# A fused block (depthwise convolution, then 16 experts) on one core: left-over tokens placed ahead of the last image, a hand-written order for the drain of the image loop, and the last image combined and stored in halves

## The chip, the cores and the metric

The kernel runs on 1 core of one Trainium2 chip. The metric is the device time of one execution in microseconds (us), lower is better; it is compared as a median over runs of both kernels. The engines are called as the profile calls them: PE (TensorE matmul; PEld its weight loads), DVE (VectorE), ACT (ScalarE), POOL (GpSimd) and SP (SyncE, which here only issues transfers; its rows appear as SPq).

## The reference

Sixteen images of 128 channels and 28 x 28 pixels (784) go through two residual branches. `x = x + conv(LN(x))`, where LN is over channels and conv is a 3 x 3 depthwise convolution, a scale and ReLU, a pruning (a channel of an image whose maximum is under 4.0 becomes zero), a 1 x 1 convolution (128 x 128), a scale and ReLU and a second pruning at 0.001. Then each pixel is a token of 128 numbers, and

```python
gate_logits = einsum('bsd,de->bse', LN(t), wg)          # 16 experts
top_vals, top_idx = top_k(gate_logits, 2); top_w = softmax(top_vals)
for e in range(16):
    h = silu(x @ w0[e]) * (x @ w1[e])                   # 128 -> 256
    out = out + dense_w[..., e:e+1] * (h @ wo[e])       # 256 -> 128
t = t + out
```

so each of the 12,544 tokens adds the weighted results of its two best experts.

## The kernel before

There are three stages.

**The image loop.** `over_images` runs steps 0 to 19; step `s` does the layer norm of image `s`, the convolution of image `s-1`, the pruning, the 1 x 1 convolution and the token logits of image `s-2`, and the placing of the tokens of image `s-3`. Six tiles of 128 tokens of each image make a "round"; the last 16 pixels of all 16 images are collected in `left` and make two tiles of their own, round 16, placed last. A round goes through `tokens` (PE), `token_squares` (ACT), `token_rstd`, `choose`, `one_hot` (DVE), `positions` (PE) and `place`, `find_slots`, `fill_rows` (DVE), `token_rows` (ACT); then POOL's `send` writes each tile twice, once for each of the two experts, into a buffer `sent` in device memory, ordered by expert: 12 indirect transfers for a round, 4 for the left-over tokens. Steps 16 to 19 are the drain: fewer and fewer images are in flight.

**The table.** After the last round PE counts tokens per expert, DVE works out which 128-token units each expert step reads (`table`), and 16 pads are written.

**The expert steps.** 16 half steps (128 tokens) and 98 pair steps (256 tokens). SP loads a step's rows from `sent` (`load`), PE transposes and multiplies, ACT and DVE do the gate, ACT scales, and POOL writes the results to `result`, one indirect transfer for 128 tokens (212 in all). The half steps need only rounds 0 to 13 in `sent`; the first pair step waits for every send. A pair step is loaded into one of 8 slots, and only once the results of the previous user of that slot have landed. Alongside, for images 0 to 11, SP fetches the two results of each token, DVE adds them, PE transposes them and DVE adds them to the image (`sum_results`, `early_back`, `add_early`), and SP stores it. After the last step this is done for images 12 to 15 and the left-over tokens: the tail.

Each engine runs its instructions in the order of the program and waits on semaphores; no scheduler reorders them.

Of the kernel before, what the change touches and what calls it, by code (L numbers as in the profile page):

```python
# [19 lines left out]
P = 128  # L20
# [23 lines left out]

ROW = P + 2
# [10 lines left out]
WARM = 24  # L56

# [4 lines left out]
def block_kernel(nc, x, dw_w, dw_b, g1, b1, m1, v1, pw_w, pw_b, g2, b2, m2, v2, wg, w0, w1, wo, out):  # L62
    with ExitStack() as ctx:
# [53 lines left out]
        sq2 = sb("sq2", [P, TPI, P])  # L117
        ls = sb("ls", [P, 6, TPI])
        lg = sb("lg", [P, TPI, EXPERTS])
        top8 = sb("top8", [P, TPI, 8])  # L120
        idx8 = sb("idx8", [P, TPI, 8], U32)
        idxf = sb("idxf", [P, TPI, TOP])
        gate = sb("gate", [P, 4, TPI])
        hot = sb("hot", [P, TPI, TOP, EXPERTS])
        hotm = sb("hotm", [P, TPI, EXPERTS], BF16)
        used = sb("used", [P, BATCH + 2, EXPERTS], BF16)
        usedn = sb("usedn", [P, EXPERTS])
        pos = sb("pos", [P, TPI, EXPERTS])
        hotpos = sb("hotpos", [P, TPI, TOP, EXPERTS])
        slotf = sb("slotf", [P, TPI, TOP])  # L130
# [34 lines left out]
        w32, x32 = sb("w32", [P, 2, 2 * HIDDEN]), sb("x32", [P, 2, P])  # L165
# [24 lines left out]
        def buffers(r, p):  # L190

            return (rest_rows, rest_slot) if isinstance(r, int) and r == BATCH else (rows[:, p, :, :, :], slot[:, p, :, :])

        def tile_of(t):
            return tokP[:, t // 3, t % 3, :]
# [4 lines left out]
        late_T = [pair[1], pair[2]]  # L200
# [20 lines left out]
            sem(s) for s in ("choose_step", "place_step", "gate_step", "used_step", "pos_read", "used_done")]  # L221
        sending, choosing = sem("sending"), sem("choosing")
# [12 lines left out]
        y_in = sems("y_in", 2)  # L235
# [39 lines left out]
        def round_at(s, p, d, loop):  # L275

            if not loop and not 0 <= s - d <= BATCH:
                return None
            return s - d, (p - d) % 2, RTILES if not loop and s - d == BATCH else TPI
# [56 lines left out]
        def _(sp):  # L336
# [49 lines left out]
            def fetch(b, to):  # L386
                if b >= 2:
                    sp.wait_ge(ysum_done, b - 1)
                for k in range(TOP):
                    sp.dma_start(to[:, b % 2, k, :, :], result[k * TOKENS + b * (TPI * P):k * TOKENS + (b + 1) * (TPI * P), :]  # L390
                                 .rearrange("(p t) d -> p t d", p=P)).then_inc(y_in[b % 2], 16)
# [5 lines left out]
            def load_step(s, row):  # L397
# [3 lines left out]
                for b in range(EARLY):  # L401
                    if n == fetched_at(b):
                        fetch(b, yin_early)
# [7 lines left out]
            fetch(EARLY, yin_early)  # L411
# [4 lines left out]
            for b in range(EARLY + 1, BATCH):  # L416
                fetch(b, yin_early if b == EARLY + 1 else yin_late)
            for b in range(EARLY):
                if fetched_at(b) + 9 >= PAIRS + LAG:
                    store(b, TPI * P)  # L420
            store(EARLY, TPI * P)
            sp.wait_ge(rest_added, 1)
            for b in range(EARLY + 1, BATCH):
                store(b, PIXELS)
            sp.wait_ge(stored, 16 * BATCH)
# [3 lines left out]
        def _(pool):  # L429
# [46 lines left out]
            def send(r, k, tiles):  # L476
                pool.wait_ge(rows_done, r + 1)
# [3 lines left out]
                for t in range(tiles):  # L481
                    for c in range(TOP):
                        if isinstance(r, int) and r == BATCH:
                            k = t
# [8 lines left out]
            over_images(pool, step)  # L493

# [10 lines left out]
        def _(act):  # L505
# [48 lines left out]
            def token_squares(r, p, n):  # L554

                act.wait_ge(tok_done, r + 1)
                for t in range(n):
                    ins = a.activation(sq2[:, t, :], tile_of(t)[:, 0:P], ACT.Square, scale=P ** -0.5,  # L558
                                       accum_out=ls[:, 0, t:t + 1])
                ins.then_inc(sq2_done, 1)  # L560
                act.wait_ge(sq2_done, r + 1)
                a.activation(ls[:, 1, 0:n], ls[:, 0, 0:n], ACT.Ln, bias=eps[:, 1:2]).then_inc(ln2_step, 1)
                act.wait_ge(ln2_step, r + 1)
                a.activation(ls[:, 2, 0:n], ls[:, 1, 0:n], ACT.Exp, scale=-0.5).then_inc(rs20_done, 1)

            def token_rows(r, p, n, loop):

                act.wait_ge(lg_done, r + 1)
                if loop or 2 <= r < BATCH:
                    act.wait_ge(sent_done[p], (r - p) * (8 * TOP * TPI))  # L570
                to = buffers(r, p)[0]
                for t in range(n):
                    ins = a.activation(to[:, t, 0, 0:P], tile_of(t)[:, 0:P], ACT.Copy, scale=ls[:, 5, t:t + 1])
# [8 lines left out]
            def gate_exp(r, p, n):  # L582
                act.wait_ge(gap_done, r + 1)
                a.activation(gate[:, 1, 0:n], gate[:, 0, 0:n], ACT.Exp).then_inc(exp_done, 1)
# [3 lines left out]
            def step(s, p, loop):  # L588
# [8 lines left out]
                if not loop and s == BATCH + 2:  # L597
                    act.wait_ge(x1_kept, BATCH)
                    a.copy(left[:, :, :], xres[:, :, TPI * P:]).then_inc(x1_kept, 1)
# [16 lines left out]


# [40 lines left out]
        def _(dve):  # L658
# [110 lines left out]
            def token_rstd(r, p, n):  # L769
                dve.wait_ge(rs20_done, r + 1)  # L770
                link = chain(dve, choose_step, CHOOSE, r)
                rstd = ls[:, 5, 0:n]
                link(refine(link, ls[:, 0, 0:n], EPS, ls[:, 2, 0:n], ls[:, 3, 0:n], ls[:, 4, 0:n], rstd))
                m = min(n, TPI // 2)
                v.tensor_tensor(lg[:, 0:n, :].rearrange("p (b t) e -> p b t e", t=m), tokP[:, 0:n // m, 0:m, P:],
# [3 lines left out]
            def choose(r, p, n):  # L779
# [4 lines left out]
                for t in range(n):  # L784
                    ins = v.max(top8[:, t, :], lg[:, t, :])
                link(ins)
                v.tensor_tensor(gate[:, 0, 0:n], top8[:, 0:n, 1], top8[:, 0:n, 0], ALU.subtract).then_inc(gap_done, 1)
                for t in range(n):
                    ins = v.max_index(idx8[:, t, :], top8[:, t, :], lg[:, t, :])
                link(ins)  # L790
                v.tensor_copy(idxf[:, 0:n, :], idx8[:, 0:n, 0:TOP]).then_inc(choose_step, 1)

            def one_hot(r, p, n, k):

                dve.wait_ge(choose_step, r * CHOOSE + (6 + k))
                if k == 0:
                    v.tensor_tensor(hot[:, 0:n, :, :].rearrange("p t k e -> p (t k) e"),
                                    iota_e[:, :].unsqueeze(1).to_broadcast([P, n * TOP, EXPERTS]),
                                    idxf[:, 0:n, :].rearrange("p t k -> p (t k)").unsqueeze(2)
                                    .to_broadcast([P, n * TOP, EXPERTS]), ALU.is_equal).then_inc(choose_step, 1)  # L800
                else:
                    v.tensor_tensor(hotm[:, 0:n, :], hot[:, 0:n, 0, :], hot[:, 0:n, 1, :], ALU.add).then_inc(hot_done, 1)

            def place(r, p, n):


                dve.wait_ge(exp_done, r + 1)
                v.tensor_scalar(gate[:, 2, 0:n], gate[:, 1, 0:n], 1.0, None, ALU.add).then_inc(gate_step, 1)
                dve.wait_ge(hot_done, r + 1)
                v.tensor_reduce(usedn[:, :], hotm[:, 0:n, :].rearrange("p t e -> p e t"), axis=AX.X, op=ALU.add  # L810
                                ).then_inc(used_step, 1)
                dve.wait_ge(gate_step, r * 2 + 1)
                v.reciprocal(gate[:, 3, 0:n], gate[:, 2, 0:n]).then_inc(gate_step, 1)
# [4 lines left out]
                v.tensor_tensor(pos[:, 0:n, :], posP[:, 0:n, :],  # L818
                                base_e[:, :].unsqueeze(1).to_broadcast([P, n, EXPERTS]), ALU.add).then_inc(pos_read, 1)

            def fill_rows(r, p, n, loop):

                if loop or 2 <= r < BATCH:
                    dve.wait_ge(sent_done[p], (r - p) * (8 * TOP * TPI))
                first = r * TPI
# [3 lines left out]
                v.tensor_copy(to[:, 0:n, 0, P], gate[:, 3, 0:n])  # L829
                v.tensor_tensor(to[:, 0:n, 1, P], gate[:, 3, 0:n], gate[:, 1, 0:n], ALU.mult)  # L830
                v.tensor_copy(to[:, 0:n, :, P + 1].bitcast(I32), at)

            def find_slots(r, p, n, k):

                if k == 0:
                    dve.wait_ge(pos_read, r + 1)
                    for c in range(TOP):
                        ins = v.tensor_tensor(hotpos[:, 0:n, c, :], hot[:, 0:n, c, :], pos[:, 0:n, :], ALU.mult)
# [447 lines left out]
```

## Time and profile before

| | |
|---|---|
| median of 3 runs | 612.15 us (611.9 to 613.49) |
| profiled execution: its time / its span | 612.09 us / 610.4 us |
| busy: PE, DVE, ACT, POOL | 544.4, 449.9, 366.6, 417.4 us |
| mean granted clock of PE | 0.947 |

The span runs from the first to the last instruction. POOL's 417.4 us leave out a pause of 0.3 us behind each of its transfers. Times below are us from the start of the span.

### The profile page before, as it was taken

To read this page: it belongs to the slowest core of one execution; us is meant where nothing else is said; L and a number is where in the kernel's file an instruction comes from. 1 tells how busy PE (TensorE), PEld (TensorE's weight loads), DVE (VectorE), ACT (ScalarE), POOL (GpSimd) and SP (SyncE) were. 2 spreads that over 40 slices of the span, in tenths; PEclk is the share of its full clock that TensorE was granted. 3 is DMA by queue.
4 is the path that set the end of the run, shared out by engine and by line. 5 is a ranking of instruction groups with operands and counts; after the bars stand their busy time and mean duration, and the time that the engine had idled before them with its cause. 6 is when DMAs were issued, how large, how long until landed. Compare 5 with 4: busy or idle time off the path is not lost.

```text
span 610.4 us, 12372 instructions
## 1 busy us (share of the span) xinstructions
PE 544.4 (89%) x3813; PEld 459.5 (75%) x3813; DVE 449.9 (74%) x1348; ACT 366.6 (60%) x1020; POOL 417.4 (68%) x433
## 2 busy tenths in 40 slices
PE   7999999999999998432999999999999999999923
PEld 6666666666666666321799999999999999999912
DVE  3569999999999999957456666677677767777724
ACT  2246666566666665532267777776777777777710
POOL 4005777777777777777775677777777777777750
PEclk8999999999999999875799999999999999999975
DMA  8879411111111111115632333555555555455438
GB/s 166 195 201 350 150 53 54 53 52 52 52 52 52 52 52 49 52 49 106 139 93 80 98 103 101 159 179 162 163 179 177 163 179 175 133 167 183 166 116 284
DMA packets 54419, 76.98 MB, mean 126 GB/s; under 512 B 13152, under 2 KB 38624, under 8 KB 54368
## 3 DMA queue, kind: packets, MB, share of 16 engines
q1 hardware_dynamic: 37616, 48.74, 28.3%
q0 software_dynamic: 13056, 26.97, 13.4%
q10 hardware_dynamic: 3696, 0.64, 0.9%
q8 instruction: 26, 0.43, 0.3%
q14 instruction: 25, 0.20, 0.1%
HBM read 39.75 MB, written 36.56 MB: 125 GB/s over the span
## 4 chain that ended last, share of the span: by engine, by line
PE 59%; DVE 17%; ACT 8%; issue 6%; DMA 6%; POOL 2%; DVEq 0%; SPq 0%; POOLq 0%; ACTq 0%
PE pair L1238 20%; PE pair L1246 12%; PE pair L1091 6%; PE pair L1115 5%; PE pair L1225 3%; DMA result<-hs,acc_x 3%; DVE acc_x L766 3%; ACT sq L558 3%; PE pair L1100 2%; PE pair L1079 2%; PE pair L1069 2%; PE pair L1231 2%; POOL result L500 2%; DVE pair L742 2%; ACT hs L547 1%
## 5 line engine op out<-in xcount | busy, mean ns | idle before, releaser
L500 POOL DMA_INDIRECT result<-hs,acc_x x212 | 217.2, 1024 | 69.4 <-issue 56.6
L485 POOL DMA_INDIRECT sent<-rows,slot x192 | 189.0, 984 | 88.0 <-issue 56.1
L1020 DVE TENSOR_TENSOR acc_x<-xpad,pair 128x512 f32<-128x512 f32 (+1 forms) x114 | 74.1, 650 | 86.3 <-ACT xpad L647 85.6
L1238 PE MATMUL pair<-xT_hi,wup_hi 128*128 128x256 f32 x392 | 118.8, 303 | 0.0
L1091 PE MATMUL pair<-xpad,tap_diag 128*128 128x392 f32 x320 | 111.9, 496 | 6.0 <-ACT hs L542 6.0
L1246 PE MATMUL pair<-wo_sb,acc_x 128*128 x848 | 113.0, 274 | 0.6 <-DVE acc_x L1020 0.6
L1238 PE MATMUL pair<-xT_hi,wup_lo 128*128 128x256 f32 x392 | 111.0, 283 | 0.0
L1238 PE MATMUL pair<-xT_lo,wup_hi 128*128 128x256 f32 x392 | 110.8, 283 | 0.0
L1246 PEld LDWEIGHTS pair<-wo_sb,acc_x 128*128 128x128 f32 x848 | 104.4, 191 | 1.0 <-issue 1.0
L1091 PEld LDWEIGHTS pair<-xpad,tap_diag 128*128 128x128 f32 x320 | 59.4, 189 | 55.2 <-DVE xpad L726 9.5
L647 ACT ACTIVATE xpad<-pair 128x512 f32<-128x512 f32 (+1 forms) x114 | 64.6, 567 | 57.4 <-PE pair L1238 51.6
L742 DVE SCALAR_TENSOR_TENSOR pair<-xpad,taps,pair 128x392 f32<-128x392 f32 x128 | 79.2, 629 | 10.2 <-PE pair L1091 7.9
L1238 PEld LDWEIGHTS pair<-xT_lo,wup_hi 128*128 128x128 f32 x392 | 75.1, 192 | 0.0
L1238 PEld LDWEIGHTS pair<-xT_hi,wup_hi 128*128 128x128 f32 x392 | 75.1, 191 | 0.0
L1238 PEld LDWEIGHTS pair<-xT_hi,wup_lo 128*128 128x128 f32 x392 | 74.8, 191 | 0.0
L1012 DVE TENSOR_TENSOR wup_lo<-w,wup_hi 128x512 fp32r<-128x512 f32 x98 | 68.0, 694 | 4.1 <-ACT wup_hi L627 3.7
L640 ACT ACTIVATE hs<-pair,acc_x 128x128 f32<-128x128 f32 x212 | 67.8, 371 | 1.7 <-PE pair L1246 1.7
L558 ACT ACTIVATE sq<-pair 128x128 f32<-128x128 f32 x98 | 25.6, 283 | 69.5 <-PE pair L1115 69.5
L627 ACT CAST wup_hi<-w 128x512 fp32r x98 | 60.1, 613 | 2.7 <-issue 2.0
L1225 PE MATMUL pair<-ident,acc_x 128*128 128x128 f32 x212 | 42.1, 274 | 2.4 <-DMA acc_x<-sent 1.6
L630 ACT CAST xT_hi<-pair 128x256 fp32r<-128x256 f32 x98 | 36.6, 374 | 8.9 <-PE pair L1225 7.8
L1015 DVE TENSOR_TENSOR xT_lo<-pair,xT_hi 128x256 fp32r<-128x256 f32 x98 | 40.9, 417 | 0.1
(210 smaller groups left out, 791.4 us busy)
## 6 DMA issues: line engine op xcount, KB each, us to landing
acc_x<-sent SPq DMA_DIRECT2D x98, 130.0 KB, 2.1
rows<-result SPq DMA_DIRECT2D x28, 384.0 KB
xres<-in_x SPq DMA_DIRECT2D x16, 392.0 KB, 3.8
out_x<-xres SPq DMA_DIRECT2D x13, 384.0 KB
w<-in_L_ffn_w SPq DMA_DIRECT2D x2, 2048.0 KB, 13.6
result<-hs,acc_x POOLq DMA_INDIRECT x212
sent<-rows,slot POOLq DMA_INDIRECT x192
sent<-padrow SPq DMA_DIRECT2D x1, 2080.0 KB, 14.3
```

The source lines that it names most:

```text
L485: g.indirect_dma_start(out=sent, out_offset=bass.IndirectOffsetOnAxis(ap=to[:, t, c:c + 1], axis=0), in_=from_[:, t, c, :], in_offset=None ...
L500: g.indirect_dma_start(out=result, out_offset=bass.IndirectOffsetOnAxis(ap=xd[:, u, h, P + 1:P + 2].bitcast(I32), axis=0), in_=yb[:, u, h, ...
L627: a.copy(wup_hi[:, s % 2, :], w01[:, bass.ds(expert, 1), :, :].rearrange("p o a m -> p (o a m)")).then_inc(whi_done, 1)
L640: ins = a.activation(yb[:, u, h, :], yP[t % 2][:, h - where.start, :], ACT.Copy, scale=xd[:, u, h, P:P + 1])
L647: a.activation(hidden(sg[:, t % 2, :], width), hidden(upP[t % 2][:, 0, :], width), ACT.Silu).then_inc(silu_done, 1)
L742: ins = v.scalar_tensor_tensor(sums, xpad[:, p, r0:r0 + HALF_ROWS, t % 3:t % 3 + WIDTH], taps[:, t:t + 1], sums, ALU.mult, ALU.add)
L1012: v.tensor_tensor(wup_lo[:, s % 2, :], w01[:, bass.ds(expert, 1), :, :] .rearrange("p o a m -> p (o a m)"), wup_hi[:, s % 2, :].bitcast(F3 ...
L1020: v.tensor_tensor(hidden(hh[:, t % 2, :], width), hidden(sg[:, t % 2, :], width), hidden(upP[t % 2][:, 1, :], width), ALU.mult).then_inc(h ...
L1091: ins = t_.matmul(convP[:, h, :].rearrange("p (r c) -> p r c", c=WIDTH), tap_diag[:, k, :], xpad[:, p, r0:r0 + HALF_ROWS, k % 3:k % 3 + WI ...
L1225: ins = t_.transpose(xTP[:, h - where.start, :], xd[:, u, h, 0:P], ident[:, :])
L1238: ins = t_.matmul(upP[k][:, c // 2, c % 2 * PAIR:(c % 2 + 1) * PAIR], wp[:, k, chunk], xp[:, k, :, :].rearrange("p h n -> p (h n)"), start ...
L1246: ins = t_.matmul(yP[k][:, h, :], hh[:, k, c * PAIR + h * P:c * PAIR + (h + 1) * P], wo_sb[:, bass.ds(expert, 1), c, :].rearrange("p o d - ...
```

## The change

- The left-over tokens become round 15 and the last image's six tiles round 16: the left-over round is taken ahead of the last image by PE, ACT and DVE. POOL sends the last image first, then the left-over tokens. For this the token arrays get two tiles more, and the left-over logits a place of their own in PSUM.
- Steps 17 to 19 of the loop are written out by hand. In step 16, DVE takes the maximum of the last image (`prune1`) ahead of `choose` of image 14.
- PE gets 16 and 12 matmuls without a use of their result (`keep_warm`) in the drain.
- `set_places` (constants of the table) moves from step 17 to step 0; `find_slots` of the last image comes while PE works on the table.
- In the tail SP stores images 11 and 12 before it waits for the last results. Images 14 and 15 are fetched in halves without a wait between them; their halves are summed one by one; image 15 is transposed, added and stored in halves.

```diff
@@ over_images: steps 17 to 19 go @@
-            for s in range(BATCH, BATCH + 4):
-                step(s, s % 2, False)
+            step(BATCH, 0, False)
...
@@ gpsimd @@
+            send(BATCH - 2, 0, TPI)
+            send(LAST_ROUND, 1, TPI, slots_found=BATCH)
+            send(REST_ROUND, 0, RTILES, slots_found=BATCH + 1)
...
@@ vector, step() and behind it @@
                     token_rstd(*tokens_at)
+                if not loop and s == BATCH:
+                    prune1(BATCH - 1, 1, False)
                 if tokens_at:
                     choose(*tokens_at)
...
+            one_hot(*before_last, 0)
+            one_hot(*before_last, 1)
+            for k in range(3):
+                prune2(BATCH - 1, 1, k)
...
+            place(*before_last)
+            slots_of(*before_last)
+            for of in (rest, last):
+                token_rstd(*of)
+                choose(*of)
+                one_hot(*of, 0)
+                one_hot(*of, 1)
+                place(*of)
...
@@ vector, tail @@
-            for b in range(EARLY + 2, BATCH):
-                sum_results(b, False)
-                add_late(b - 1)
-            add_late(BATCH - 1)
+            sum_half(BATCH - 2, 0)
+            sum_half(BATCH - 2, 1)
+            add_late(BATCH - 3)
+            sum_half(BATCH - 1, 0)
+            add_late(BATCH - 2)
+            sum_half(BATCH - 1, 1)
+            add_last(0)
+            add_last(1)
...
@@ tensor @@
+            keep_warm(16)
+            pointwise(BATCH - 1, 1, False)
+            positions(BATCH - 2, 0, TPI, False)
+            keep_warm(12)
+            tokens(REST_ROUND, 0, RTILES, False)
+            tokens(LAST_ROUND, 1, TPI, False)
+            positions(REST_ROUND, 0, RTILES, False)
+            positions(LAST_ROUND, 1, TPI, False)
```

The order on DVE behind the image loop, before: `L785` to `L791` are `choose` of image 14, `L797` and `L802` its `one_hot`, `L749` and `L752` the maximum and pruned weights of image 15, `L808` and after the placing of image 14.

```order
L775 TENSOR_TENSOR lg<-pair,ls 128x96
L785 MAX top<-lg 128x8 x6
L787 TENSOR_TENSOR gate<-top 128x6
L789 MAX_INDEX idx<-top,lg 128x8 x6
L791 CAST idxf<-idx 128x12
L797 TENSOR_TENSOR hot<-iota_e,idxf 128x192
L802 TENSOR_TENSOR hotm<-hot 128x96
L749 TENSOR_REDUCE mk<-hs 128x1
L752 SCALAR_TENSOR_TENSOR pwm<-mk,pwT 128x128
L808 TENSOR_SCALAR gate<-gate 128x6
```

The same place in the changed kernel (`L793`, `L796` are `prune1`; `L803` to `L810` are `prune2`, which makes the last image's `x1`).

```order
L825 TENSOR_TENSOR lg<-pair,ls 128x96
L793 TENSOR_REDUCE mk<-hs 128x1
L796 SCALAR_TENSOR_TENSOR pwm<-mk,pwT 128x128
L836 MAX top<-lg 128x8 x6
L838 TENSOR_TENSOR gate<-top 128x6
L840 MAX_INDEX idx<-top,lg 128x8 x6
L842 CAST idxf<-idx 128x12
L849 TENSOR_TENSOR hot<-iota_e,idxf 128x192
L854 TENSOR_TENSOR hotm<-hot 128x96
L803 TENSOR_REDUCE mk<-hs 128x1
L806 TENSOR_SCALAR mk<-mk 128x1
L810 SCALAR_TENSOR_TENSOR acc_x<-hs,mk,xres 128x784
```

The maximum of image 15 has moved ahead of the choice of experts of image 14, and `prune2` of image 15 ahead of the placing of image 14.

The order on SP at the very end, before (`L390` fetches the two results of an image, `L415` those of the left-over tokens, `L395` stores an image):

```order
L395 DMA out_x<-xres 128x768
L390 DMA rows<-result 128x768 x2
L415 DMA yre<-result 128x2x128 x2
L390 DMA rows<-result 128x768 x2
L390 DMA w<-result 128x768 x4
L395 DMA out_x<-xres 128x768 x2
L395 DMA out_x<-xres 128x784 x3
```

The same end in the changed kernel (`L405` and `L438` fetch, `L434` the left-over tokens, `L410` and `L447` store):

```order
L410 DMA out_x<-xres 128x768
L405 DMA rows<-result 128x768 x2
L410 DMA out_x<-xres 128x768 x2
L434 DMA yre<-result 128x2x128 x2
L405 DMA rows<-result 128x768 x2
L438 DMA w<-result 128x384 x8
L410 DMA out_x<-xres 128x784 x2
L447 DMA out_x<-xres 128x384
L447 DMA out_x<-xres 128x400
```

Two stores have moved ahead of the last fetches, the four fetches of the last two images have become eight of half the size, and the last store two.

## Rows read from the trace of the kernel before

**Rows 1.** One stretch: us, busy PE, PEld, DVE, ACT, POOL, granted clock, DMA share, GB/s.

```profile
480.00:572.00 92.00, 91.20 (x789) 90.87 (x788) 66.78 (x121) 68.46 (x171) 71.46 (x68) 1.00 0.55 172
```

**Rows 2.** POOL's waits from 303 to 592: us in total, times, longest.

```profile
POOL result L500 <- ACT hs L640: 12.9, 31, 1.5
```

**Rows 3.** Timeline of POOL: start, us, line, [idle before <-releaser].

```profile
283.33 0.97 POOL L485 DMA_INDIRECT sent<-rows,slot  x1 [0.30 <-issue]
...
302.54 1.14 POOL L485 DMA_INDIRECT sent<-rest_rows,rest_slot  x1 [0.30 <-issue]
303.99 1.15 POOL L500 DMA_INDIRECT result<-hs,acc_x  x1 [0.30 <-issue]
...
321.93 0.97 POOL L500 DMA_INDIRECT result<-hs,acc_x  x1 [0.80 <-ACT hs L640]
...
328.64 0.97 POOL L500 DMA_INDIRECT result<-hs,acc_x  x1 [1.50 <-ACT hs L640]
...
341.71 0.96 POOL L500 DMA_INDIRECT result<-hs,acc_x  x1 [1.64 <-issue]
...
589.32 0.97 POOL L500 DMA_INDIRECT result<-hs,acc_x  x1 [0.30 <-issue]
```

**Rows 4.** SP's waits from 290 to 575.

```profile
SPq L381 <- DMA result<-hs,acc_x: 181.5, 89, 4.8
```

**Rows 5.** The chain that ended last, through the drain: start, us, what.

```profile
250.29 1.75 PE pair L1115 x12
...
255.33 0.57 DVE top L785 x6
...
258.00 0.97 DVE mk L749
...
259.38 3.00 PE pair L1100 x4
...
265.72 3.04 PE pair L1115 x12
...
274.53 0.27 DVE hotm L802
...
281.26 0.17 DVE padf L908
...
298.02 0.89 PE pair L1231 x8
```

**Rows 6.** A stretch of the drain, columns as in rows 1.

```profile
256.00:258.00 2.00, 0.00 (x0) 0.00 (x0) 1.90 (x16) 1.84 (x8) 1.39 (x3) 0.50 0.10 33
```

**Rows 7.** Timeline of DVE in the first step of the image loop.

```profile
14.65 0.97 DVE L726 TENSOR_TENSOR xpad<-cen,pair 128x784 f32<-128x784 f32 x1 [2.58 <-PE pair L1079]
```

**Rows 8.** Timeline of POOL, one long result transfer.

```profile
447.36 1.55 POOL L500 DMA_INDIRECT result<-hs,acc_x  x1 [0.30 <-issue]
```

**Rows 9.** Timeline of DVE at the same time.

```profile
447.12 0.95 DVE L982 TENSOR_TENSOR cen<-rows 128x768 f32<-128x768 f32 x1
```

**Rows 10.** Timeline of DVE in the tail.

```profile
582.72 0.56 DVE L988 TENSOR_TENSOR xres<-pair,xres 128x384 f32<-128x384 f32 x1 [1.19 <-PE pair L1193]
...
585.10 0.96 DVE L993 TENSOR_TENSOR xres<-pair,xres 128x768 f32<-128x768 f32 x1 [0.97 <-PE pair L1202]
...
603.83 0.96 DVE L982 TENSOR_TENSOR cen<-w 128x768 f32<-128x768 f32 x1 [2.03 <-DMA w<-result]
...
606.42 0.96 DVE L993 TENSOR_TENSOR xres<-pair,xres 128x768 f32<-128x768 f32 x1 [0.77 <-PE pair L1202]
```

**Rows 11.** SP's waits from 560 to 611.

```profile
SPq L390 <- DVE cen L982: 4.3, 1, 4.3
```

**Rows 12.** The chain that ended last, in the tail.

```profile
593.39 4.66 DMA rows<-result
...
599.42 4.38 DMA w<-result
```

**Rows 13.** A DMA issue in the tail: KB, median us to landing.

```profile
out_x<-xres ACTq DMA_DIRECT2D x1, 104.0 KB, 8.7
```

More of the change, by code:

```diff
@@ L410, in _ @@
                 sp.wait_ge(y_out[n % SLOTS], results_out(n))
-            fetch(EARLY, yin_early)
+            fetch(EARLY)
+            for b in range(EARLY):
+                if fetched_at(b) + 9 >= PAIRS + LAG:
+                    store(b, TPI * P)
+            store(EARLY, TPI * P)
             for n in range(needs(EARLY), PAIRS):
@@ L583, in gate_exp @@
                 act.wait_ge(gap_done, r + 1)
-                a.activation(gate[:, 1, 0:n], gate[:, 0, 0:n], ACT.Exp).then_inc(exp_done, 1)
+                a.activation(gate[:, 1, columns(r, n)], gate[:, 0, columns(r, n)], ACT.Exp).then_inc(exp_done, 1)
             act.wait_ge(dve_set, 5)
@@ L615, in _ @@
             over_images(act, step)
+            rest, last = (REST_ROUND, 0, RTILES), (LAST_ROUND, 1, TPI)
+            norm1(BATCH - 1, 1)
+            keep_x1(BATCH - 2, 0)
+            gate_exp(BATCH - 2, 0, TPI)
+            norm2(BATCH - 1, 1)
+            act.wait_ge(x1_kept, BATCH - 1)
+            a.copy(left[:, 0:BATCH - 1, :], xres[:, 0:BATCH - 1, TPI * P:]).then_inc(left_done, 1)
+            token_rows(BATCH - 2, 0, TPI, False)
+            token_rows2(BATCH - 2, 0, TPI)
+            token_squares(*rest)
+            token_squares(*last)
+            gate_exp(*rest)
+            keep_x1(BATCH - 1, 1)
+            token_rows(*rest, False)
+            token_rows2(*rest)
+            gate_exp(*last)
+            token_rows(*last, False)
+            token_rows2(*last)
             act.wait_ge(padat_done, 1)
@@ L783, in choose @@
                 dve.sem_inc(choosing, 1)
-                for t in range(n):
+                at = columns(r, n)
+                for t in range(at.start, at.stop):
                     ins = v.max(top8[:, t, :], lg[:, t, :])
                 link(ins)
-                v.tensor_tensor(gate[:, 0, 0:n], top8[:, 0:n, 1], top8[:, 0:n, 0], ALU.subtract).then_inc(gap_done, 1)
-                for t in range(n):
+                v.tensor_tensor(gate[:, 0, at], top8[:, at, 1], top8[:, at, 0], ALU.subtract).then_inc(gap_done, 1)
@@ L891, in step @@
                     set_up()
-                if not loop and s == BATCH + 1:
                     set_places()
@@ L929, in _ @@
                             ).then_inc(cnt_dve, 1)
+            slots_of(*last)
             dve.wait_ge(tbl_pe, 1)
@@ L1122, in positions @@
                     pe.wait_ge(used_done, r)
-                ins = t_.matmul(posP[:, 0:n, :], before[:, :], hotm[:, 0:n, :], start=True, stop=False)
+                first = columns(r, n).start
+                ins = t_.matmul(posP[:, 0:n, :], before[:, :], hotm[:, first:first + n, :], start=True, stop=False)
                 ins = t_.matmul(posP[:, 0:n, :], ones_bf[:, :], used_at(r).unsqueeze(1).to_broadcast([P, n, EXPERTS]),
@@ L1154, in _, with keep_warm @@
             over_images(pe, step)
+            def keep_warm(times):
+                for k in range(times):
+                    t_.matmul(pair[1][:, 0, 0:PAIR], before[:, :], before[:, :].unsqueeze(1).to_broadcast([P, 2, P]),
+                              start=True, stop=True)
+            keep_warm(16)
[6 more added lines that the diff above has]
+            positions(LAST_ROUND, 1, TPI, False)
             def counts_at(b, row):
@@ L1160, in _ @@
             pe.wait_ge(used_done, BATCH)
[L1161 removed]
+            for b in range(BATCH - 2):
                 counts_at(b, b + 1)
+            counts_at(BATCH - 2, REST_ROUND + 1)
             t_.matmul(pair[0][:, 1, 2 * EXPERTS:3 * EXPERTS], ones_bf[:, :], used[:, HEAD_ROUNDS, :], start=True, stop=True)
```

244 lines of the change are left out of this document (147 added, 97 removed).

## The prediction

> **What bounds the kernel now.** I read four views. First the busy time by stage. In a stretch of the pair steps PE is busy 91.20 of 92 us, and POOL 71.46 us in 68 transfers [rows 1]. That looks like PE alone. But behind each transfer POOL pauses 0.30 us that wait for nothing the trace shows, and 71.46 + 68 x 0.30 = 91.9 us: both engines are full, side by side.
>
> Then the timeline of POOL [rows 3]. POOL sends without a break until the left-over tokens' last transfer ends at 302.54 + 1.14 = 303.68, and starts on the results at 303.99. From there to the start of the last one, at 589.32, lie 211 transfers in 285.33 us, 1.352 us each; an undisturbed one takes 0.97 + 0.30 = 1.27. Its waits for ACT's results are 12.9 us in 31 places [rows 2], of which 31 x 0.30 is the pause that is always there: 12.9 - 9.3 = 3.6 us are true waits. The rows show where: 0.80 and up to 1.50 us between 321.93 and 328.64, at the turn from half steps to pair steps [rows 3]. One gap of 1.64 us at 341.71 has no releaser. Otherwise POOL never waits again: **it has 3.6 us to give, at most about 5.**
>
> Third, SP's waits: 89 of its loads waited 181.5 us for POOL's results [rows 4], since a slot is loaded again only when its results have landed. So PE cannot run away from POOL by more than the 8 slots.
>
> Last, the chain through the drain and the tail [rows 5, 12]. The drain is a chain over all engines from the last image's convolution to the first half step at 298.02, with PE at the lower clock for much of it (0.50 of 2.4 GHz from 256 to 258, behind an idle stretch) [rows 6]. The tail runs from the last result to 610.4 through fetch, sum, transposition, addition and store.
>
> **The change, part by part: the drain.** The maximum of image 15 no longer stands behind the choice of image 14's experts: 258.00 - 255.33 = 2.7 us earlier [rows 5]. If `keep_warm` holds the clock, the 1 x 1 convolution (3.00 us) and the logits (3.04, where the same twelve took 1.75 at full clock) [rows 5] lose about 1.3 us each, 2.6 in all; if it doesn't, nothing. Its 28 matmuls lie in PE's idle time, ahead of work that waits for DVE anyway. The left-over round no longer stands behind the last image: from the last image's `hotm` to the first table operation were 281.26 - 274.53 = 6.7 us [rows 5]; about 1.3 us of counting remain (an estimate: the trace does the same behind the left-over round), so 5.4 less. Against this, the left-over tokens' logits and choice now stand ahead of the last image's on PE and DVE: some 2 us (estimate; bounds 0 and the 5.4 saved). Sum: 2.7 + 2.6 + 5.4 - 2 = **8.7 us earlier**, about 6 without the clock. The half steps would begin near 289.5.
>
> What that is worth is set by POOL. It still has to send the last 28 transfers until 303.68, whenever PE is ready, as long as it is fed: the last image's rows are wanted at 283.33 [rows 3]. They are found behind the first part of the table work, which now begins near 281.26 - 8.7 = 272.6; even 10 us of DVE work behind that leaves 0.7 us. So POOL's sends neither gain nor lose. The left-over rows, sent last, are wanted 15 us later still. In the results, POOL now has its backlog from the first transfer on: the half steps are 8 us further when it begins. Its 3.6 us of waits go. The gap at 341.71 I leave as it is (bounds: 0 and 1.64 - 0.30 = 1.34 us gained). PE's other 5 us are lost again as waits for loads: **what is late next is the load of each pair step.** Term: **-3.6 us** (bounds 0, if PE's waits make POOL wait in turn, and -8.7, if POOL's long transfers shrink as well).
>
> POOL's long transfers are the unknown here. In the stretch of rows 1 its 68 transfers take 71.46 - 68 x 0.97 = 5.5 us more than undisturbed ones [rows 1]. One of them: a transfer that began at 447.36, while a DVE sum was running from 447.12 for 0.95 us, took 1.55 [rows 8, 9], so it ended 448.91, or 0.84 behind the sum's end: it looks held until the sum was over. The Trainium skill (SBUF — State Buffer, "Who interferes with whom") says that a DVE instruction with both inputs in SBUF and a GpSimd instruction that reads SBUF contend, and that the second to start blocks until the first is done. By that rule the transfer would run 0.97 from 448.07, to 449.04; the trace is 0.13 short of it, and otherwise agrees. Every such sum still runs once in the changed kernel, so I cost it at nothing. With POOL and PE standing differently to each other, more or fewer transfers may meet one; that is a rival below.
>
> **Other edits.** `set_places` in step 0 lies in 2.58 us of DVE's idle time [rows 7]; it is some seven tiny instructions, and if they did not fit, the excess would be a microsecond at most. Wider token arrays and the new place of `x32` cost nothing on any engine.
>
> **The tail.** SP's stores of images 11 and 12 wait for additions that end by 585.10 + 0.96 = 586.1 [rows 10], ahead of the last result's landing, so nothing queues behind them there; they leave the last microseconds, where they stood between the fetches and the other stores. Before, the fetch of image 15 waited 4.3 us for a sum [rows 11] and landed at 599.42 + 4.38 = 603.80 [rows 12]; now its four halves are issued at once, and DVE becomes the bound. From the landing of image 13 at 593.39 + 4.66 = 598.05 [rows 12], DVE has: one sum of 0.96, the left-over addition (0.4, an estimate), four half sums and two half additions at 0.56 (a 128 x 384 addition) [rows 10], and two additions of 0.96: 0.96 + 0.4 + 6 x 0.56 + 2 x 0.96 = 6.6 us, so 604.7; one wait for PE's last transposition adds some 0.4: 605.1. Before, the last addition ended at 606.42 + 0.96 = 607.38 [rows 10]: 2.3 us. The last store carries half the bytes: 0.3 more (estimate). Term: **-2.6 us**. Bounds: 0, if the transfers themselves are the limit, and -4.3, the whole wait removed. The store of the left-over columns takes 8.7 us to land [rows 13]; with fewer stores beside it that should shrink, otherwise it is late next and takes about 0.6 of this back.
>
> **The sum.** The profiled execution took 612.09 us, within 0.1 of the median. 612.09 - 3.6 - 2.6 = **605.9 us**.
>
> **The rivals.**
> - *The whole drain passes* (601 us = 612.09 - 8.7 - 2.6). PE's own work would be the bound and POOL follow it, since its long transfers come only when the two are out of step. For it: PE is busy 99% of the pair steps. Against it: POOL is just as full, and its 1.27 us x 212 leave no 8.7 us unless the 5.5 us per 92 shrink.
> - *The drain is worth nothing* (609.5 = 612.09 - 2.6). PE waits for loads, the results come later, and POOL's 3.6 us of waits only move. For it: the slots tie the two in a ring. Against: POOL has 8 us of results in hand.
> - *The tail is worth nothing* (608.5 = 612.09 - 3.6). The stores or the left-over store end at the same time. For it: 8.7 us to landing [rows 13]. Against: two stores are gone from there.
> - *Slower: POOL meets DVE in each pair step* (615.7). Once loads gate PE, POOL and DVE stand in a fixed phase to each other, for all 98 pair steps. If one of a step's two transfers then starts while DVE's 128 x 512 subtraction with two SBUF inputs runs, each pair step pays. At 0.1 us that is 9.8 us: 612.09 - 6.2 + 9.8 = 615.7. It decides from 6.2 / 98 = 0.063 us per pair on. For it: such holds are in the trace [rows 8, 9]. Against: the pair steps with the most loads waited for [rows 4] run at PE's full rate now. The Trainium skill (SBUF — State Buffer, "Who interferes with whom") would make such a hold certain wherever the two meet; no row here shows how often they would.
> - *The clock isn't held* is no case of its own: 6 us of drain are still more than the 3.6 that POOL takes.
>
> **How the numbers follow.** Forecast 0.55 (its own range 603.5 to 608); whole drain 0.12; drain worth nothing 0.13; tail worth nothing 0.12; slower 0.08. A measurement of this kernel can tell about 0.3%, 1.8 us, from no change. The first four cases lie 2.6 us or more below, so faster is 0.55 + 0.12 + 0.13 + 0.12 = 0.92, less 0.03 for those that end near the edge: 0.89. The slower case is spread around its 0.082 us per pair (where it is over 0.3%): 0.06 slower, and 0.05 same. The range reaches from near the whole drain, 601.5, to just above the drain worth nothing, 609.8; about 0.06 of the first lies below and 0.1 of the others above.
>
> **What would show it.** Right: the first half step near 289.5; POOL's sends still ending near 303.7; no POOL wait between 304 and the last result; PE waiting for loads in the early pair steps; the last result issued near 585.7; the last addition 2.3 us nearer to it. Wrong: POOL idle around 283; transfers of POOL longer than 1.1 us in step after step; a last result that comes later than 589.3; a last store that lands no sooner behind the last result.

## The result: 606.06 us, 1% faster

The changed kernel took 606.06 us (median of 4 runs, 605.62 to 606.61), the kernel before beside it 612.54 (4 runs, 611.90 to 613.49): a ratio of 0.9899, with a 95% interval of 0.9880 to 0.9919. The forecast was 605.9, in a range of 601.5 to 609.8. The profiled executions took spans of 610.4 and 604.4 us, 6.0 less, and it is on these that the parts can be measured.

Where the 6.0 us come from, by the timeline of POOL of both kernels:

| stretch | before, us | after, us | difference |
|---|---|---|---|
| start to POOL's first send | 51.10 | 51.26 | +0.16 |
| first send to first result | 252.89 | 254.07 | +1.18 |
| first result to the last one's start | 285.33 | 281.37 | -3.96 |
| last result's start to the end | 21.08 | 17.70 | -3.38 |

The first three are the expert stage and what the drain gave it (-2.6), the fourth is the tail.

**POOL's results.** The groups of POOL's transfers on the profile page of the changed kernel (busy, mean ns of one, idle just before them), and its waits:

```profile
L526 POOL DMA_INDIRECT result<-hs,acc_x x212 | 218.0, 1028 | 64.6 <-issue 55.5
L508 POOL DMA_INDIRECT sent<-rows,slot x192 | 190.2, 991 | 87.8 <-issue 54.6
```

```profile
POOL result L526 <- issue: 55.5, 182, 0.3
...
POOL result L526 <- ACT hs L684: 9.1, 30, 0.3
```

The longest wait is now 0.3 us, where it was 1.5 [rows 2]. 182 + 30 = 212 transfers, each with its pause of 0.30 us and nothing else. In the kernel before, the same group had 69.4 us of idle time and 217.2 busy. So POOL's idle time fell by 4.8 us: the 3.6 us of true waits, and 1.2 which are the gap at 341.71 [rows 3], gone as well. The transfers themselves took 0.8 more, which is less than two executions of the changed kernel differ by (218.0 here, 219.6 in its other trace).

**POOL's sends** end 1.3 us later, at 304.01 + 1.01 = 305.02 (302.54 + 1.14 before [rows 3]). POOL's timeline:

```profile
277.50 1.48 POOL L508 DMA_INDIRECT sent<-rows,slot  x1 [0.30 <-issue]
...
300.02 1.15 POOL L508 DMA_INDIRECT sent<-rest_rows,rest_slot  x1 [0.31 <-issue]
...
304.01 1.01 POOL L508 DMA_INDIRECT sent<-rest_rows,rest_slot  x1 [0.30 <-issue]
305.33 0.97 POOL L526 DMA_INDIRECT result<-hs,acc_x  x1 [0.30 <-issue]
...
586.70 0.97 POOL L526 DMA_INDIRECT result<-hs,acc_x  x1 [0.31 <-issue]
```

and DVE's at the same times:

```profile
277.36 0.42 DVE L1007 TENSOR_TENSOR cell_in<-upto,step_of 16x272 bf16<-16x272 bf16 x1
277.71 0.41 DVE L894 TENSOR_TENSOR hotpos<-hot,pos 128x96 f32<-128x96 f32 x2
...
299.91 0.42 DVE L1095 COPY w<-w 128x512 f32 x1
```

A send of 0.97 us took 1.48 where it met the end of the cell table and the last image's slot computation (it ended at 278.98, 0.86 behind the latter), and 1.15 where it met a half step's weight copy: the copy ended at 300.33, the transfer at 301.17, 0.84 behind it, the same distance as in [rows 8, 9]. Both kinds of DVE work now lie beside sends; the copies stood partly beside results before. The last 28 sends together take 1.03 us more than 0.97 each, where they took 0.21: that is 0.8 of the 1.18 in the table, and the rest is among the sends of the loop. From the first send to the first result were 252.7 and 252.9 us in the two traces with the old drain, and 252.9 to 254.2 in the twelve with the new one.

**The drain.** PE's timeline:

```profile
250.98 1.74 PE L1207 MATMUL pair<-centre_wg,acc_x 128*128 128x144 f32 x12 [0.47 <-DVE acc_x L810]
252.56 1.91 PE L1252 MATMUL pair<-before 128*128 128x256 bf16 x16
257.27 2.98 PE L1192 MATMUL pair<-hs,pwm 128*128 128x392 f32 x4 [2.80 <-DVE pwm L796]
...
260.47 2.72 PE L1252 MATMUL pair<-before 128*128 128x256 bf16 x12
263.82 0.76 PE L1207 MATMUL pair<-centre_wg,left 128*128 128x144 f32 x4 [0.63 <-DVE left L967]
264.42 1.63 PE L1207 MATMUL pair<-centre_wg,acc_x 128*128 128x144 f32 x12
...
284.91 3.91 PE L1290 MATMUL pair<-before 128*128 128x256 bf16 x24
289.57 0.33 PE L1336 MATMUL pair<-ident,acc_x 128*128 128x128 f32 x1 [0.75 <-DMA acc_x<-sent]
...
290.99 1.06 PE L1342 MATMUL pair<-xpad,w 128*128 128x128 f32 x8
```

and DVE's maximum of the last image and first table operation:

```profile
255.92 0.97 DVE L793 TENSOR_REDUCE mk<-hs 128x1 f32<-128x784 f32 x1
...
273.81 0.16 DVE L987 TENSOR_TENSOR padf<-pair,base_e 1x16 f32<-1x16 f32 x1 [0.46 <-PE pair L1274]
```

The first table operation comes 7.45 us earlier (281.26 in [rows 5]), the first half matmul 6.9 (the chain has it at 291.15, and at 298.02 in [rows 5]). In this trace the logits of image 14 already began 0.7 us later (250.98 for 250.29 [rows 5]); counted from there, the maximum came 2.8 us sooner. The granted clock, by stretches of the same trace (columns as in [rows 1]):

```profile
252.50:254.50 2.00, 1.97 (x18) 1.50 (x17) 1.89 (x4) 1.71 (x13) 1.51 (x2) 1.00 0.11 33
254.50:257.20 2.70, 0.00 (x0) 0.00 (x0) 2.17 (x8) 2.09 (x4) 1.98 (x3) 0.87 0.15 49
257.20:260.00 2.80, 2.73 (x4) 1.28 (x5) 2.31 (x23) 0.21 (x1) 2.19 (x3) 0.50 0.17 55
...
263.80:266.00 2.20, 2.18 (x16) 2.01 (x16) 2.02 (x13) 1.33 (x7) 1.65 (x2) 1.00 0.17 57
```

The first filling matmuls end 2.80 us before the maximum lets the convolution start, the clock falls to 0.50 (1.2 GHz) in that idle time, and the convolution takes 2.98 us, as before. The logits do run at 2.4 GHz: 1.63 us, where [rows 5] has 3.04.

What PE now waits for is the loads of the early pair steps, 6.2 us in 10 places (1.6 in 3 before):

```profile
PE pair L1336 <- DMA acc_x<-sent: 6.2, 10, 1.2
```

**The tail.** DVE's timeline:

```profile
594.51 0.96 DVE L1059 TENSOR_TENSOR cen<-rows 128x768 f32<-128x768 f32 x1 [2.38 <-DMA rows<-result]
...
600.39 0.55 DVE L1082 TENSOR_TENSOR xres<-pair,xres 128x384 f32<-128x384 f32 x1
601.46 0.56 DVE L1082 TENSOR_TENSOR xres<-pair,xres 128x384 f32<-128x384 f32 x1 [0.53 <-PE pair L1307]
```

From image 13's sum to the end of the last addition are 602.02 - 594.51 = 7.5 us; before, from its landing, 607.38 - 598.05 = 9.3 [rows 10, 12]. Image 13's fetch itself is through 0.9 us sooner behind the last result (594.51 - 586.70 = 7.81; 598.05 - 589.32 = 8.73 before [rows 3, 12]). Together the last addition ends 2.7 us nearer to the last result's start (15.3 for 18.1), and from the last addition to the end are 2.4 us instead of 3.0.

### The profile page after: what moved, and what is told of

It is laid out like the page before. It is cut to its first block, busy times and chain, and to the rows that moved or that the text cites. A ratio compares the mean times of both kernels' runs of the same rounds, so it can differ in the third digit from the quotient of the medians.

```text
span 604.4 us, 12438 instructions
## 1 busy us (share of the span) xinstructions
PE 547.6 (91%) x3841; PEld 460.5 (76%) x3841; DVE 450.1 (74%) x1352; ACT 367.3 (61%) x1020; POOL 419.4 (69%) x433
## 4 chain that ended last, share of the span: by engine, by line
PE 46%; POOL 14%; DVE 12%; issue 12%; DMA 8%; ACT 7%; SPq 1%; DVEq 0%; POOLq 0%; ACTq 0%
PE pair L1349 14%; PE pair L1357 9%; POOL result L526 7%; POOL sent L508 6%; PE pair L1183 6%; DMA result<-hs,acc_x 4%; PE pair L1207 3%; DMA acc_x<-sent 3%; PE pair L1336 3%; PE pair L1161 2%; DVE acc_x L810 2%; PE pair L1342 2%; PE pair L1171 2%; ACT sq L586 2%; PE pair L1192 2%
## 5 line engine op out<-in xcount | busy, mean ns | idle before, releaser
L526 POOL DMA_INDIRECT result<-hs,acc_x x212 | 218.0, 1028 | 64.6 <-issue 55.5
L691 ACT ACTIVATE xpad<-pair 128x512 f32<-128x512 f32 (+1 forms) x114 | 64.7, 567 | 57.7 <-PE pair L1349 51.4
## 6 DMA issues: line engine op xcount, KB each, us to landing
w<-in_L_ffn_w SPq DMA_DIRECT2D x2, 2048.0 KB, 13.3
```

The costliest lines, as they stand in the source:

```text
L526: g.indirect_dma_start(out=result, out_offset=bass.IndirectOffsetOnAxis(ap=xd[:, u, h, P + 1:P + 2].bitcast(I32), axis=0), in_=yb[:, u, h, ...
L691: a.activation(hidden(sg[:, t % 2, :], width), hidden(upP[t % 2][:, 0, :], width), ACT.Silu).then_inc(silu_done, 1)
```

## The experiments

The theory: POOL's transfers bound the expert stage, so the drain's gain passes only as far as POOL waited for PE; the tail adds its own. Rival A: PE bounds, and all of the drain passes. Rival B: the drain is worth nothing.

### The two halves of the change apart

The first kernel has the new drain with the old fetches, sums, transpositions and stores of the last images; the second the reverse.

> The new drain with the tail of the kernel before. Theory (POOL's transfers bound the expert stage; an earlier first half step is worth only the 3.6 us for which POOL waited there, and the gap of 1.3 us in its row, less 1.3 us by which its sends now end later): about -3.2 us against before, 608.5 to 610. Rival A (PE's steps bound, the whole 6.9 us of the earlier first half step come through): about 605.5. Rival B (the drain is worth nothing, the tail is all): 612.3.

> The drain of the kernel before with the new tail. Theory: the tail is worth by itself what it is worth beside the new drain, 2.6 to 3.4 us, so 609.1 to 609.9, and the gains of the two halves add up to that of the whole change (6.5 us) within 0.8 us. Rival B (the tail is all): 606. Rival (a POOL that finishes 4 us later leaves the tail other work to wait for, and the two do not add): under 1.5 us.

Drain only: 608.18 us (8 runs, 605.99 to 610.97) against 612.25 on the same chip, ratio 0.9934 (0.9907 to 0.9960). Tail only: 609.33 (10 runs), 0.9955 (0.9939 to 0.9970). So -4.1 and -2.9 us, 7.0 together; the whole change gave 6.5. Within their intervals (-5.7 to -2.4 and -3.7 to -1.8) they add, and neither is all of it. The drain alone came 0.9 us better than its -3.2, within its interval. POOL's results with the drain only, from its groups:

```profile
L518 POOL DMA_INDIRECT result<-hs,acc_x x212 | 216.7, 1022 | 64.6 <-issue 54.0 <-ACT hs L676 10.7
```

and with the tail only, from the groups and from the timeline:

```profile
L509 POOL DMA_INDIRECT result<-hs,acc_x x212 | 216.8, 1023 | 69.4 <-issue 58.3 <-ACT hs L649 11.0
```

```profile
342.00 0.97 POOL L509 DMA_INDIRECT result<-hs,acc_x  x1 [1.63 <-issue]
```

The idle time is exactly that of the kernel before (69.4) without the new drain, gap included, and that of the changed kernel (64.6) with it.

### The start of the half steps, moved

An edit meant to delay the half steps went wrong first:

```
@@ at the program's start, not in the drain
-            for k in range(WARM):
+            for k in range(WARM + 48):      (the second kernel: + 96)
```

> The changed kernel with 48 more filling matmuls (some 5 us) ahead of PE's first half step. Theory (POOL bound; the first half matmul stands 13.9 us ahead of the end of POOL's sends, and 9.3 are enough for POOL never to wait): nothing to 0.6 us more than the changed kernel, 606.0 to 606.7. Rival A (PE bound): 4.5 to 5 us more, about 610.8.

> The changed kernel with 96 more filling matmuls (some 10 us) ahead of PE's first half step, which then stands some 3.5 to 4 us ahead of the end of POOL's sends (5.7 in the kernel before). Theory: POOL's waits come back, 5 to 6 us of them, 611 to 612. Rival A (PE bound): 10 us more, 616. Rival B (the start of the half steps matters nothing): 606.

607.52 us (ratio 0.9923, 0.9897 to 0.9950) and 608.53 (0.9941, 0.9920 to 0.9963). The name `WARM` occurs in two loops, and the added matmuls ran ahead of the first image: these runs say nothing of the theory. They show what a later start is worth. POOL's first send, in the one and in the other:

```profile
53.48 1.14 POOL L508 DMA_INDIRECT sent<-rows,slot  x1 [32.53 <-DVE slot L901]
```

```profile
55.25 1.14 POOL L508 DMA_INDIRECT sent<-rows,slot  x1 [34.96 <-DVE slot L901]
```

2.2 and 4.0 us later than in the changed kernel's trace (51.26; the traces with the same start have 50.2 to 51.8), for 1.9 and 2.9 us more time than the changed kernel beside the next runs. By these figures most of a later start passes to the end; the interval of the first still overlaps that of the changed kernel, that of the second doesn't.

The edit in the right loop, with the changed kernel itself beside it:

```
             ins.then_inc(tbl_pe, 1)
-            for k in range(WARM):
+            for k in range(WARM + 48):      (the second kernel: + 96)
```

> The changed kernel once more, as the measure for the three runs beside it: 605 to 608 by both theories. The start of POOL's first send (51.3 us in its first trace) moves from run to run, and the span should move with it.

> The changed kernel with 48 more filling matmuls just ahead of PE's half steps (the second loop of them; in the run meant for this they had landed in the loop at the program's start). The first half matmul comes some 5 us later and still about 9 us ahead of the end of POOL's sends. Theory (POOL bound, 9.3 us ahead are enough): 0 to 0.6 us over the changed kernel beside it. Rival A (PE bound): 4.5 to 5 us over it.

> The same with 96 more: the first half matmul some 10 us later, about 4 us ahead of the end of POOL's sends. Theory: POOL's waits return, some 5 us with the gap of 1.3 us, so 5 to 6.5 us over the changed kernel beside it, which is also where the drain's gain ended: between the tail alone and 1.5 us over it. Rival A (PE bound): 10 us over it. Rival B (the start of the half steps matters nothing): 0.

The changed kernel again: 605.66 us (6 runs; ratio 0.9893, 0.9873 to 0.9914). With 48 more matmuls 606.08 (6 runs; 0.9907, 0.9882 to 0.9932), with 96 more 610.85 (12 runs; 0.9974, 0.9955 to 0.9993): +0.4 and +5.2 us, where rival A asked for 5 and 10 and rival B for nothing. POOL's results with 96 more, and two rows of its timeline:

```profile
L526 POOL DMA_INDIRECT result<-hs,acc_x x212 | 219.6, 1036 | 70.9 <-issue 58.3 <-ACT hs L684 12.7
```

```profile
331.51 0.97 POOL L526 DMA_INDIRECT result<-hs,acc_x  x1 [1.49 <-ACT hs L684]
...
344.58 0.96 POOL L526 DMA_INDIRECT result<-hs,acc_x  x1 [1.63 <-issue]
```

The waits and the gap are back, in the same places. With 48 more:

```profile
L526 POOL DMA_INDIRECT result<-hs,acc_x x212 | 216.1, 1019 | 68.0 <-issue 58.6 <-ACT hs L684 9.4
```

The lead is the time from the start of the first half matmul to the end of POOL's last send, both from the timelines. Seven traces:

| kernel | first half matmul | last send ends | lead | POOL idle before results | lead + idle |
|---|---|---|---|---|---|
| 96 more | 300.73 | 305.10 | 4.4 | 70.9 | 75.3 |
| before | 297.85 | 303.68 | 5.8 | 69.4 | 75.2 |
| tail only | 298.13 | 304.15 | 6.0 | 69.4 | 75.4 |
| 48 more | 295.47 | 302.75 | 7.3 | 68.0 | 75.3 |
| no filling (below) | 291.88 | 303.94 | 12.1 | 64.6 | 76.7 |
| changed | 290.99 | 305.02 | 14.0 | 64.6 | 78.6 |
| drain only | 291.10 | 305.13 | 14.0 | 64.6 | 78.7 |

In the first four the sum is the same, so each microsecond of lead takes one from POOL's idle time. In the last three only the 212 pauses of 0.30 us are left, and in the seven traces that the table leaves out (leads of 14.0 to 15.3) too: 64.6 or 64.7. By the line the one passes into the other at 75.3 - 64.6 = 10.7 us of lead; no trace lies between 7.3 and 12.1. The changed kernel has 14.0: some 3.3 us of what the drain gained buy nothing. The expectation for 48 more took 9.3 us to be enough, and 9 us to be left; 7.3 were left, and 3.4 us of idle time came back. That its time rose by 0.4 only is not explained by the waits, though the two intervals leave room for some 2 us. In the traces its transfers took 216.1 us busy, those of the changed kernel beside it 219.6. But that trace is of the slowest of the changed kernel's six runs (607.40), and this one of the second fastest of its six (605.14). Whether the difference is the phase that the delay set or scatter stays open.

### Without the filling matmuls in the drain

```
-            keep_warm(16)
             pointwise(BATCH - 1, 1, False)
             positions(BATCH - 2, 0, TPI, False)
-            keep_warm(12)
```

> The changed kernel without the 28 filling matmuls in the drain. Theory (POOL bound): the clock falls again for the logits, the first half matmul comes 1.3 to 3 us later and still over 9.3 us ahead of the end of POOL's sends, so the same as the changed kernel within 0.6 us (605.5 to 606.6). Rival A (PE bound): all of it comes through, 1.3 to 3 us over it, 607.3 to 609.

605.37 us (6 runs), ratio 0.9868 (0.9841 to 0.9896): the same as the changed kernel within the intervals. The last image's logits took this on PE:

```profile
264.38 2.48 PE L1207 MATMUL pair<-centre_wg,acc_x 128*128 128x144 f32 x12
```

2.48 us instead of 1.63, at a granted clock of 0.64 from 264.30 to 266.80, where the changed kernel had 1.00 from 263.80 to 266.00. So the filling does bring the logits to 2.4 GHz, and it is worth nothing, since the lead stays above 10.7 us.

### The tail's two parts

The first kernel puts the two stores back behind the fetches; the second is the drain alone with the stores early, and with the last two images whole.

```
             fetch(EARLY)
-            for b in range(EARLY):
-                if fetched_at(b) + 9 >= PAIRS + LAG:
-                    store(b, TPI * P)
-            store(EARLY, TPI * P)
...
+            for b in range(EARLY):
+                if fetched_at(b) + 9 >= PAIRS + LAG:
+                    store(b, TPI * P)
+            store(EARLY, TPI * P)
             sp.wait_ge(rest_added, 1)
```

> The changed kernel with the two stores put back behind the fetches of the last images. Theory (the tail's gain comes in two parts, the last image in halves the larger): 0.3 to 1.0 us over the changed kernel. Rival (the stores' new place is all of the tail's gain): 3 to 3.6 us over it. Rival (it is worth nothing): the same.

> The drain alone (608.2 us) with the two stores early as well, the last images fetched, summed and stored whole as before. Theory: 0.3 to 1.0 us under the drain alone, the last result's start to the end of the span 20.2 to 20.9 us (21.2 in the drain alone, 17.5 in the changed kernel). Rival (the stores are all of the tail's gain): 17.5 us there, some 605.

Stores late: 608.93 us (12 runs), ratio 0.9932 (0.9905 to 0.9958), so 0.4% or some 2.4 us over the changed kernel's 0.9893. Stores early, images whole: 608.45 (7 runs), 0.9919 (0.9890 to 0.9948), 0.9 us better by the ratio than the drain alone, which the intervals don't part. The kernel before ran at 614.20 beside these, so the ratios are compared here. The stretch from the last result's start to the end of the span says it more sharply. The last result with the stores late (span 604.6), and with the images whole (606.3):

```profile
585.16 0.97 POOL L526 DMA_INDIRECT result<-hs,acc_x  x1 [0.30 <-issue]
```

```profile
586.75 0.97 POOL L518 DMA_INDIRECT result<-hs,acc_x  x1 [0.30 <-issue]
```

19.4 and 19.6 us; with both edits 17.7, with neither 21.1 (before) and 21.2 (drain only). Beside the new drain the halves are thus worth 1.8 to 1.9 us and the early stores 1.6 to 1.8. These are single traces, and the stretch of the same new tail runs from 16.8 to 18.4 us in its ten, but both kernels lie outside that. The stores had been expected at 0.3 to 1.0: by these traces they are nearly twice the upper end.

### Two versions that relieve POOL

If a DVE operation holds the transfer that meets it, then fewer or shorter ones must help. In the first kernel the copy of a half step's weights is ScalarE's:

```
                 elif s < HALVES:
+                    a.copy(w32[:, s % 2, :], w01[:, bass.ds(expert, 1), :, :].rearrange("p o a m -> p (o a m)")
+                           ).then_inc(w_copied, 1)
                     act.wait_ge(xT_pe, s + 1)
```

and the second has besides, on DVE, each pair step's subtraction in two:

```
-                    v.tensor_tensor(wup_lo[:, s % 2, :], ...)
+                    for q in (slice(0, HIDDEN), slice(HIDDEN, 2 * HIDDEN)):
+                        v.tensor_tensor(wup_lo[:, s % 2, q], ...)
```

> The changed kernel with the sixteen copies of a half step's weights moved from VectorE to ScalarE. Theory (a VectorE copy of 512 wide from SBUF to SBUF holds the POOL transfer beside it by 0.1 to 0.2 us): six to eight held transfers fewer, POOL's sends end up to 0.6 us earlier, so 0.5 to 1.2 us under the changed kernel, if ScalarE's longer half steps still stay ahead of POOL. Rival (the held transfers are not the copies' doing, or ScalarE holds POOL alike): the same, or up to 1 us over where ScalarE falls behind POOL.

> The kernel with the weights' copies on ScalarE and, in each pair step, VectorE's subtraction of 512 columns from SBUF in two of 256. Theory (a POOL transfer is held until the VectorE operation that it meets is through): the hold beside a subtraction falls from some 0.33 us to half, 1 to 2.5 us under the kernel with the copies on ScalarE (604.5), so 602 to 603.5. Rival (POOL gets no turn between the two, or VectorE is then held instead and the pair steps come late): the same or over it.

Copies on ScalarE: 604.49 us (6 runs), ratio 0.9874 (0.9849 to 0.9898), 1.2 under the changed kernel beside it; the intervals overlap. With the subtraction in halves besides: **601.00 us** (6 runs, 600.50 to 601.24), ratio 0.9793 (0.9767 to 0.9818). That is 3.5 us less by the times, 5.0 by the ratios (the kernel before ran at 614.20 beside it), and 4.4 less than the kernel without filling beside it (605.37): more than was expected, and faster than the kernel before and the changed one beyond both intervals. The results' group with the copies on ScalarE, and a held transfer of its timeline with the DVE instruction that it met:

```profile
L526 POOL DMA_INDIRECT result<-hs,acc_x x212 | 218.4, 1030 | 64.6 <-issue 57.6 <-ACT hs L686 7.0
```

```profile
417.68 1.35 POOL L526 DMA_INDIRECT result<-hs,acc_x  x1 [0.30 <-issue]
```

```profile
417.50 0.69 DVE L1099 TENSOR_TENSOR wup_lo<-w,wup_hi 128x512 fp32r<-128x512 f32 x1 [0.23 <-ACT wup_hi L671]
```

and the same with the subtraction in halves:

```profile
L526 POOL DMA_INDIRECT result<-hs,acc_x x212 | 214.0, 1009 | 64.6 <-issue 58.2 <-ACT hs L686 6.4
```

```profile
406.48 1.09 POOL L526 DMA_INDIRECT result<-hs,acc_x  x1 [0.30 <-issue]
```

```profile
406.30 0.76 DVE L1100 TENSOR_TENSOR wup_lo<-w,wup_hi 128x256 fp32r<-128x256 f32 x2
```

Both transfers began 0.18 us behind the start of a subtraction. The one ended at 419.03, 0.84 behind the subtraction's end at 418.19; the other at 407.57, 0.85 behind 406.72, where the first half of 0.42 us ended, though the second half was still running. The holds of all 212 transfers, summed as what exceeds 0.97 us in the transfers over 1.02, are 13.3 us in the first and 8.4 in the second. The subtractions held nearly as many transfers in both, 30 and 27, but for 0.34 us each in the first and 0.17 in the second. POOL's idle time is 64.6 us in both, so between its first result and its last only its own transfers can have become shorter.

## Why the prediction came out as it did

The total was right to 0.2 us, and the mechanism (POOL's waits cap the drain, the tail adds) is what the runs show. Several of its terms missed: in the pair of traces the drain gave 2.6 us where 3.6 were forecast, and the tail 3.4 for 2.6. These two cancelled, so that the total came this near is luck. The halves run alone (-4.1 and -2.9) have intervals that hold the forecast and the traced terms alike, so the sizes below rest on one trace of each kernel.

- **Drain, 8.7 us earlier: missed, 6.9.** The failed step is the clock gain of 2.6 us: half of it came. The logits ran at 2.4 GHz (1.63 us for 3.04), the convolution at 1.2 (2.98 for 3.00), since PE had been idle for 2.8 us behind the filling and the clock fell in that time. The other parts came close up to the first table operation, 7.45 us earlier; from there to the first half matmul PE took 0.6 us longer than before (17.2 for 16.6), waiting 0.75 us for the first load. (The sum, 298.02 - 8.7, gives 289.3 for the first half step and not the 289.5 of the text.) The half that was missed didn't matter, as the forecast had argued: without any filling the time is the same.
- **Its worth, -3.6: the cap was right, and the balance around it was not worked out.** The true waits went whole. The gap at 341.71, left as it was, went too: -1.2. What releases it is not in the rows; that it came with a lead of 7.3 us or less in the four traces that have it, and in none with 12 or more, shows that it belongs to PE's lag. Against it, "POOL's sends neither gain nor lose" failed: the stretch of sends took 1.18 us more, 0.8 of it because last-image and half-step work of DVE now met sends. And "long transfers unchanged" was off by 0.8, which scatter alone can make. -3.6 - 1.2 + 1.2 + 0.8 + 0.2 for the start gives the measured -2.6; the drain alone, over 8 runs, gave -4.1.
- **The last result, 585.7:** came at 586.70, by the same two.
- **What is late next, the loads:** right, 6.2 us in 10 waits of PE.
- **Tail, -2.6: mis-sized, -3.4.** The chain of DVE from image 13's sum to the last addition was set at 605.1 - 598.05 = 7.0 us; it took 7.5, so this part gained less than thought. What was missing are the two stores: "they leave the last microseconds" got no price. The fetches came 0.9 us sooner in the pair of traces, and the two stores are worth 1.6 to 1.8 us by themselves. The last store's 0.3 was 0.6.
- **The left-over store:** it landed in 4.6 us, not 8.7, and was not late next.
- **The rivals.** *Whole drain* is out: the kernel with 48 more matmuls lost 0.4 us for 5. *Drain worth nothing* is out by the drain alone, *tail worth nothing* by the tail alone. *POOL meets DVE in each pair step* did not happen by this change (+0.8 us over 212 transfers), but its mechanism is real and larger than its place among the rivals says: 13 us of holds per execution, of which halving one instruction gave back 4.9 in the profile.
- **The rule behind that rival.** The Trainium skill (SBUF — State Buffer, "Who interferes with whom") has a DVE instruction with two SBUF inputs and a GpSimd reader contend, the second to start blocked until the first is done. By that rule a held transfer would end 0.97 us behind the DVE instruction. The traces agree that it is held, and have it end some 0.13 us sooner; the measurement decides. In the 13 traces with subtractions of 512 columns, 442 transfers began while one had over 0.2 us to go. 386 of them were held and ended 0.83 to 0.86 us behind its end; the other 56 are told of in the last section. The multiplication `acc_x<-xpad,pair`, with one input in PSUM, was met 617 times in the same way (all 14 traces) and held none, so it is not any DVE work beside a transfer that costs.

## What to carry to other kernels

When two engines are both full, count how far the earlier one must lead at the start: here 10.7 us of PE's lead over POOL's last send, one microsecond of POOL's idle time for each that is missing and nothing beyond. (Of that idle time, 6.3 us cost 5.2 with 96 more matmuls; with 48 more, 3.4 us cost 0.4, which stays open.) Then look into the durations of the engine that sets the end: a transfer whose mean is 1.03 us and whose undisturbed time is 0.97 hides 13 us, and shortening the instruction that it meets paid more than half of what a rebuilt drain and tail did. Stores that stand between the last fetches and the last stores have a price of their own, 1.6 to 1.8 us here, even if nobody waits for them.

## What was not expected of the hardware

- A POOL transfer that meets two subtractions back to back was held by the first only: it ended 0.85 us behind the first half's end, and the two halves took 0.76 us together, 0.07 more than the one of 512 columns. Three others began in the last 0.03 us of the first half, when the second had started, and were held by the second. The send of 1.48 us is another case: three operations back to back, and it ended 0.86 us behind the last.
- The run times of the kernel with short holds lie within 0.74 us (600.50 to 601.24, 6 runs), those of the changed kernel on the same chip within 2.7 (604.69 to 607.40): the busy time of the 212 results differs by up to 3.5 us between programs with the same expert steps (216.1 with the two stores late, 219.6 in the changed kernel's second trace), and their idle time doesn't (64.7 and 64.6).
- DVE is held in turn, for much less. Where a transfer began less than 0.05 us behind the start of a subtraction, it was mostly not held (56 times in those 13 traces, 0.96 to 0.98 us), and the subtraction took 0.72 to 0.77 us instead of 0.69. So a meeting can cost POOL up to 0.53 us, or DVE up to 0.08, by which of the two came a few hundredths of a microsecond earlier. One such pair, from the changed kernel's second trace:

```profile
418.54 0.97 POOL L526 DMA_INDIRECT result<-hs,acc_x  x1 [0.30 <-issue]
```

```profile
418.50 0.77 DVE L1100 TENSOR_TENSOR wup_lo<-w,wup_hi 128x512 fp32r<-128x512 f32 x1
```
